# Keys ordered by block, row and lane; half of the first gathers and 26 of the first sums moved ahead

## What was changed

The key is built as block (6 bits), row of the table (17 bits), lane (7 bits), where it was block, lane, row; the pads of a block move from its first places to its last. Building the keys takes two more operations over the edge arrays for each direction, and one shift of the types. TensorE turns the sorted keys ahead of block 46 instead of block 48; VectorE does 30 halves of row stages ahead of the copy of the keys instead of 40, and the other 10 behind it. GpSimd then gathers the first 17 tiles as soon as the part of the table is stored that the key of tile 17 bounds, and the other 17 when the whole table is. ScalarE makes the first half's one-hots between the banks of block 47. In pass 0 TensorE does 26 sums ahead of the rank matmuls and of the wait for the backward weights, then one sum for each bank. The last three blocks of the table are filled beforehand by six copies of 1 MB within HBM from its start, in blocks 3 to 8.

```diff
-    SENTINEL = TOP | (NB << 24) | PAD_ROW
+    SENTINEL = TOP | (NB << 24) | (PAD_ROW << LANE_OF_BLOCK)
+    FIRST_SUMS = 26
+    EARLY_FIRST = 15
...
# SyncE
-            with sp.Fori(3, NB) as i:
+            PIECE = R * P // 2
+            def fill(n):
+                at = (NB - 3) * 2 * PIECE + n * PIECE
+                sp.dma_start(table_f[at:at + PIECE, :], table_f[n * PIECE:(n + 1) * PIECE, :]).then_inc(S["filled"], 16)
+            for n in range(6):
+                store_block(table_f, 3 + n, 3 + n, load=lambda a: fill(n) if a == 1 else None)
+            with sp.Fori(9, NB - 3) as i:
+                store_block(table_f, i, i)
+            sp.wait_ge(S["filled"], 6 * 16)
+            with sp.Fori(NB - 3, NB) as i:
                 store_block(table_f, i, i)
...
# GpSimd
+            pool.wait_ge(S["first_rows"], 1)
+            pool.sem_inc(S["gather_go"], 1)
+            needed = pool.value_load(blk_i[0:1, 0, HALF + 1:HALF + 2], min_val=16, max_val=16 * NB)
+            for a in range(2):
+                pool.wait_ge(stored[a], needed)
+            gather(table_f, 0, False, halves=(0,))
             for a in range(2):
                 pool.wait_ge(stored[a], NB * 16)
-            with pool.Fori(0, PASSES - 1) as i:
+            gather(table_f, 0, False, halves=(1,))
+            with pool.Fori(1, PASSES - 1) as i:
                 gather(table_f, i, False)
...
# ScalarE
-            project_pairs(AHEAD - 2, NB - 1, 0)
+            project_pairs(AHEAD - 2, NB - 3, 0)
+            project_out(NB - 3, NB - 2, 0)
+            def first_one_hots(k):
+                if k == 0:
+                    act.wait_ge(S["half_ready"], 1)
+                for n in range(3 * k, min(3 * k + 3, HALF)):
+                    a_.activation(onehot[:, 0, n, :], iota_f[:, :], ACT.Abs, bias=loc_f[:, 0, n:n + 1]).then_inc(S["hot_parts"], 1)
+                if k == 6:
+                    act.wait_ge(S["hot_parts"], HALF)
+                    both = onehot[:, 0, :, :].rearrange("p s n -> p (s n)")
+                    a_.activation(both, both, ACT.Relu, scale=-1.0, bias=1.0).then_inc(S["onehots_ready"], 1)
+            project_out(NB - 2, NB - 1, 1, between=first_one_hots)
             project_out(NB - 1, 0, (NB - 1) % 2)
-            for half in range(2):
-                one_hots(0, half)
+            one_hots(0, 1)
...
# VectorE
-                link(v.tensor_scalar(work_i[0][0:EP, 0:EC], ends_i[d][0:EP, :], ROW_BITS, TOP,
+                if d == 0:
+                    link(v.tensor_scalar(typ_i[0:EP, :], typ_i[0:EP, :], LANE_OF_BLOCK, None, ALU.logical_shift_left))
+                key_d = skeys_i[0:EP, d, 0:EC]
+                link(v.tensor_scalar(work_i[0][0:EP, 0:EC], ends_i[d][0:EP, :], ROW_BITS, 63 << 24,
+                                     ALU.logical_shift_left, ALU.bitwise_and),
+                     v.tensor_scalar(work_i[1][0:EP, 0:EC], ends_i[1 - d][0:EP, :], 4 + LANE_OF_BLOCK, TOP,
                                      ALU.logical_shift_left, ALU.bitwise_or),
-                     v.tensor_scalar(work_i[1][0:EP, 0:EC], ends_i[1 - d][0:EP, :], 4, None, ALU.logical_shift_left))
-                link(v.tensor_tensor(work_i[0][0:EP, 0:EC], work_i[0][0:EP, 0:EC], work_i[1][0:EP, 0:EC], ALU.bitwise_or))
-                link(v.tensor_tensor(skeys_i[0:EP, d, 0:EC], work_i[0][0:EP, 0:EC], typ_i[0:EP, :], ALU.bitwise_or))
+                     v.tensor_scalar(key_d, ends_i[d][0:EP, :], P - 1, None, ALU.bitwise_and))
+                link(v.tensor_tensor(work_i[0][0:EP, 0:EC], work_i[0][0:EP, 0:EC], work_i[1][0:EP, 0:EC], ALU.bitwise_or),
+                     v.tensor_tensor(key_d, key_d, typ_i[0:EP, :], ALU.bitwise_or))
+                link(v.tensor_tensor(key_d, key_d, work_i[0][0:EP, 0:EC], ALU.bitwise_or))
...
-            for n in range(2 * ROW_EARLY):
+            for n in range(2 * EARLY_FIRST):
                 row_half(n, skeys[:, 1, :])
...
-            for half in range(2):
-                stage_half(0, half, 5 * half)
-
-            dve.wait_ge(S["turned"], NB + 1)
+            stage_half(0, 0, 0)
+            link(v.tensor_scalar(blk_i[0:1, 0, HALF:HALF + 1], keys[0:1, HALF:HALF + 1], 11 + LANE_OF_BLOCK, (64 << 6) - 1,
+                                 ALU.logical_shift_right, ALU.bitwise_and))
+            link(v.tensor_scalar(blk_i[0:1, 0, HALF:HALF + 1], blk_i[0:1, 0, HALF:HALF + 1], float(NB - 1), 1.0, ALU.min, ALU.add))
+            link(v.tensor_scalar(blk_i[0:1, 0, HALF + 1:HALF + 2], blk_i[0:1, 0, HALF:HALF + 1], 16.0, None, ALU.mult))
+            dve.sem_inc(S["first_rows"], 1)
+            stage_half(0, 1, 5)
+            for n in range(2 * EARLY_FIRST, 2 * ROW_EARLY):
+                row_half(n, skeys[:, 1, :])
+
+            dve.wait_ge(S["turned"], HELD_AT + LANE // D + 1)
...
+                    if i == 0 and t == FIRST_SUMS - 1:
+                        rank_blocks()
...
# TensorE
-            with pe.Fori(UNROLLED // 2, (NB - 1) // 2) as j:
+            with pe.Fori(UNROLLED // 2, (NB - 3) // 2) as j:
...
-            project(NB - 1, (NB - 1) % 2)
+            for n in range(NB - 3, NB):
+                project(n, n % 2)
...
-            def forward_pass(i, odd, turn_next, between=4, tiles=TILES):
+            def forward_pass(i, odd, turn_next, between=4, tiles=TILES, ahead=2, after=None):
...
-                for t in range(2):
+                for t in range(ahead):
                     sum_tile(i, t)
+                if after is not None:
+                    after()
...
+            forward_pass(0, NB % 2, True, 1, ahead=FIRST_SUMS, after=send_ranks)
+            forward_pass(1, (1 + NB) % 2, True)
+            with pe.Fori(1, SORTED // 2) as j:
```

More of the change, by code:

```diff
@@ L20 @@
 ROW_BITS = 17
+LANE_OF_BLOCK = 7
 LANE_BITS = 11
@@ L229, in gnn_ffn_kernel @@
                  "ring_out ring_in restored wt_done wt_ready cmp_ready cnt_done loop_chain folded zeroed hid_done hid_ready "
-                 "rank_ready rank_done rank_next windows late_xh late_turned late_xt y_done y_kept "
+                 "filled first_rows rank_ready rank_done rank_next windows late_xh late_turned late_xt y_done y_kept "
                  "fin_ready gather_go blocks_go pool_const").split()
@@ L365, in _ @@
             g.iota(small_i[:, 0:8], pattern=[[0, 8]], base=0, channel_multiplier=1).then_inc(S["pool_const"], 1)
-            g.iota(pad_i[:, :], pattern=[[1, P]], base=PAD_ROW, channel_multiplier=0).then_inc(S["pool_const"], 1)
+            g.iota(pad_i[:, :], pattern=[[1 << LANE_OF_BLOCK, P]], base=PAD_ROW << LANE_OF_BLOCK, channel_multiplier=0).then_inc(S["pool_const"], 1)
             g.memset(ident[:, :], 0.0).then_inc(S["pool_const"], 1)
@@ L379, in _, with gather @@
             g.memset(grow[:, :, D:D + 1], 1.0).then_inc(S["pool_const"], 1)
-            def gather(table, i, backward, first=False, tiles=TILES):
-                for half in range(2):
+            def gather(table, i, backward, first=False, tiles=TILES, halves=(0, 1)):
+                for half in halves:
                     for t in range(min(HALF, tiles - half * HALF)):
@@ L454, in one_hots, with project_out @@
                 a_.activation(both, both, ACT.Relu, scale=-1.0, bias=1.0).then_inc(S["onehots_ready"], 1)
-            def project_out(n, following, odd, i=None, slot=None):
+            def project_out(n, following, odd, i=None, slot=None, between=None):
                 if following is not None:
@@ L468, in project_out @@
                     a_.activation(stage[:, half, at:at + 512], pj[k % 2][:, :], ACT.Copy).then_inc(S["proj_out"], 1)
+                    if between is not None:
+                        between(k)
                     if i is not None and k == 4 and following is not None:
@@ L878, in stage_half @@
                 kt = keys[:, bass.ds(i * TILES + half * HALF, HALF)]
-                v.tensor_scalar(rows_i[:, half, 0:HALF], kt, (1 << ROW_BITS) - 1, None, ALU.bitwise_and).then_inc(S["cmp_ready"], 1)
-                v.tensor_scalar(loc_i[:, half, 0:HALF], kt, ROW_BITS, P - 1, ALU.logical_shift_right, ALU.bitwise_and).then_inc(S["cmp_ready"], 1)
+                v.tensor_scalar(rows_i[:, half, 0:HALF], kt, LANE_OF_BLOCK, (1 << ROW_BITS) - 1,
+                                ALU.logical_shift_right, ALU.bitwise_and).then_inc(S["cmp_ready"], 1)
+                v.tensor_scalar(loc_i[:, half, 0:HALF], kt, P - 1, None, ALU.bitwise_and).then_inc(S["cmp_ready"], 1)
                 v.tensor_scalar(blk_i[0:1, half, 0:HALF], kt[0:1, :], 24, 63,
@@ L952, in prepare_ranks, with rank_blocks @@
                 dve.sem_inc(S["rank_ready"], 1)
+            def rank_blocks():
+                dg = has[0:NB, :, :]
                 dve.wait_ge(S["rank_done"], 1)
@@ L1341, in sum_tile, with send_ranks @@
                 te.matmul(ring[t % 4][:, 0:D + 1], onehot[:, half, s, :], rows[:, at, :], start=True, stop=True).then_inc(S["mm_done"], count)
[L1343 to L1351, removed]
-            pe.wait_ge(S["loop_in"], KC * 16)
```

(21 more changed lines are left out.)

## The computation

```python
def typed_pass(feat, W, bias, src_idx, dst_idx, etypes, norm_per_edge, n):
    proj = einsum('ni,rio->rno', feat, W)          # 16 relations: a table of 16 x 6250 rows
    m = proj[etypes, src_idx] + bias               # one row of the table gathered for each edge
    return segment_sum(m * norm_per_edge[:, None], dst_idx, num_segments=n)

x1 = layernorm(x)
out = x + 2 * (x1 @ loop_weight) + self_bias \
    + typed_pass(x1, Wf, ..., src, dst) + typed_pass(x1, Wb, ..., dst, src)   # forward, backward
# then out + ffn(layernorm(out)) on the nodes with the highest router weights
```

## The kernel as it stood

| what | before |
|---|---|
| median of three runs | 5056.6 us (5054.51 to 5058.15) |
| the profiled execution: time, span | 5059.74 us, 5058.0 us |
| mean granted clock of TensorE | 0.877 |
| busy: TensorE, VectorE, ScalarE, GpSimd | 82%, 61%, 44%, 63% |
| sort of the first keys done | 643.1 us |
| early part of the second sort, 80 operations of VectorE in 52.23 us | 643.2 to 695.4 us |
| projection of a block in the forward table, between two transposes | 13.95 us |
| busy by stretch, 0 to 650 us: TensorE, VectorE | 629.04, 604.84 us |
| gathers (indirect DMA issues of GpSimd) from table_f; from table_b | 1659; 833 and 730 |
| mean of one of them on GpSimd | 971 ns; 949 and 949 ns |
| chain of waits over the span, largest lines | projection (L1282) 17%, sums (L1341) 16%, gather issue (L397) 14%, gather landing 13% |

### Profiler output for the unedited kernel

The page is one execution under the profiler, slowest core; times in us unless marked ns, Lnnn a source line. Parts: engine busy times, 40 slices in busy tenths (PEclk is TensorE's granted clock), DMA queues, the critical chain, the costliest instruction groups (busy, mean ns, idle before and its releaser), DMA issues.

```text
span 5058.0 us, 74006 instructions
## 1 busy us (share of the span) xinstructions
PE 4172.0 (82%) x13090; PEld 2328.8 (46%) x13090; DVE 3087.9 (61%) x8565; ACT 2249.5 (44%) x5149; POOL 3187.1 (63%) x3338
## 2 busy tenths in 40 slices
PE   8999988777777877878887688888888888888883
PEld 4444435444444444444444355555555555555552
DVE  7999967665666666777543455555545455554555
ACT  3444444444444444435444444444444444444440
POOL 0000017777777777777777777777777777777771
PEclk9999999999999999999999787777777777777775
DMA  6333344444444454445554633333333333333333
GB/s 202 152 152 151 149 169 152 152 152 154 152 145 153 158 158 157 150 157 159 170 166 152 150 99 104 105 105 105 105 105 105 105 105 105 105 105 105 105 104 70
DMA packets 222251, 676.74 MB, mean 134 GB/s; under 512 B 59461, under 2 KB 90243, under 8 KB 197050
## 3 DMA queue, kind: packets, MB, share of 16 engines
q0 software_dynamic: 159264, 435.11, 30.9%
q1 hardware_dynamic: 62874, 240.59, 12.2%
HBM read 460.93 MB, written 214.54 MB: 134 GB/s over the span
## 4 chain that ended last, share of the span: by engine, by line
PE 39%; DMA 23%; POOL 17%; issue 10%; DVE 7%; DVEq 2%; POOLq 1%; ACT 1%; SPq 0%; ACTq 0%
PE bank L1282 17%; PE bank L1341 16%; POOL g_mem L397 14%; DMA g_mem<-table_f,rows_i 13%; DMA stage<-table_b,rows_i 4%; DMA g_mem<-table_b,rows_i 4%; DVE acc_mem L921 3%; POOL stage L397 3%; PE bank L1415 2%; PE bank L1408 2%; DMA w_mem<-table_b,rows_i 1%; DVE h_mem L725 1%; DVEq L911 1%; ACT oh_mem L451 0%; DVEq L921 0%
## 5 line engine op out<-in xcount | busy, mean ns | idle before, releaser
L921 DVE TENSOR_TENSOR acc_mem<-bank,acc_mem 128x257 f32 x3318 | 1410.8, 425 | 1764.5 <-PE bank L1341 1266.3
L1341 PE MATMUL bank<-g_mem,oh_mem 128*128 128x257 f32 x4984 | 1879.1, 486 | 610.0 <-DMA g_mem<-table_f,rows_i 309.1
L397 POOL DMA_INDIRECT g_mem<-table_f,rows_i x1659 | 1610.4, 971 | 1146.4 <-issue 891.1
L1341 PEld LDWEIGHTS bank<-g_mem,oh_mem 128*128 128x128 f32 x4984 | 956.1, 224 | 1635.1 <-DVE acc_mem L921 766.0
L1282 PE MATMUL bank<-w_mem,xts 128*128 128x512 f32 x3136 | 1450.1, 602 | 8.6 <-ACT stage L468 8.1
L451 ACT ACTIVATE oh_mem<-iota_f,loc_f 128x128 f32<-128x128 f32 x3332 | 993.2, 388 | 592.0 <-DVE loc_f L889 592.0
L468 ACT ACTIVATE stage<-bank 128x512 f32<-128x512 f32 x784 | 461.6, 594 | 1290.3 <-PE bank L1282 1277.8
L397 POOL DMA_INDIRECT g_mem<-table_b,rows_i x833 | 790.8, 949 | 261.5 <-issue 181.9
L1282 PEld LDWEIGHTS bank<-w_mem,xts 128*128 128x128 f32 x3136 | 597.0, 194 | 576.1 <-issue 543.6
L397 POOL DMA_INDIRECT stage<-table_b,rows_i x730 | 692.6, 949 | 222.4 <-issue 153.5
L1341 PE MATMUL bank<-stage,oh_mem 128*128 128x257 f32 x1460 | 467.9, 419 | 95.5 <-DMA stage<-table_b,rows_i 50.0
(11 more groups left out here) (231 smaller groups left out, 1891.3 us busy)
## 6 DMA issues: line engine op xcount, KB each, us to landing
table_f<-stage SPq DMA_DIRECT2D x98, 1024.0 KB, 3.9
table_b<-stage SPq DMA_DIRECT2D x98, 1024.0 KB, 4.4
g_mem<-table_f,rows_i POOLq DMA_INDIRECT x1659, 2.8
g_mem<-table_b,rows_i POOLq DMA_INDIRECT x833, 2.7
stage<-table_b,rows_i POOLq DMA_INDIRECT x730, 2.8
out<-h_mem SPq DMA_DIRECT2D x48, 128.0 KB, 1.7
w_mem<-in_wf SPq DMA_DIRECT2D x4, 1024.0 KB, 9.8
w_mem<-in_wb SPq DMA_DIRECT2D x2, 2048.0 KB, 13.7
```

Of the source, the lines that this page charges most:

```text
L397: g.indirect_dma_start(rows[:, s, 0:D], None, table, bass.IndirectOffsetOnAxis(rows_i[:, half, t:t + 1], 0)).then_inc(done, 16)
L921: v.tensor_tensor(to, ring[t % 4][:, 0:D + 1], to, ALU.add).then_inc(S["added"], count)
L1341: te.matmul(ring[t % 4][:, 0:D + 1], onehot[:, half, s, :], rows[:, at, :], start=True, stop=True).then_inc(S["mm_done"], count)
```

## A guess before measuring

GpSimd's gathers, 1.27 us each in the steady stretch, were taken to set the pace. 21.3 - 1.5 - 1 - 0.5, about 18 us off 5056.6, gave 5038 us, with 5025 to 5050 in 8 cases of 10.

## Timing with the edit

New time over old: 0.9979, so close to no change.

The changed kernel takes 5047.39 us, the median of 20 runs (5044.05 to 5050.72); the kernel before took 5058.04 us beside it (20 runs, 5054.38 to 5063.9). The ratio is 0.9979 with a 95% interval of 0.9973 to 0.9985, so 7.6 to 13.7 us are gained, 10.7 by the medians.

The account below looks back on a forecast made before the run.

Parts of the forecast that it names:

- GpSimd sets the pace, so 17 gathers are worth 17 x 1.25 = 21.3 us: Start of the gather queue: GpSimd starts tile 17 near 734 us instead of tile 0 at 732, gaining 21.3 us.
- The early gathers need the early sums: Pass 0: the gain lasts only if TensorE frees slots in time; 26 sums fill its wait for weights until 750.18 us.
- the seam: Pass 0 to pass 1: weights near 751 us, eight sums left beside eight banks, pass 1 near 773 us; costs 1 us.
- 1 to 2 us lost to the turned keys and the one-hots among the last banks: Last banks of the projection: turned keys and one-hots take 1 to 2 us off the gain, 1.5 in the sum.
- The keys near 693 us, seventeen gathers ended near 715 us, hidden behind the projection: Before the table is stored: sort ends some 7 us later, keys ready near 693 us, 17 gathers end near 715, hidden.
- The fill copies cost nothing to 3 us: Blocks 3 to 8: the copies that fill the table's end may cost nothing to 3 us; 0.5 in the sum.
- The way to the slower side: All 3222 gathers: row-ordered keys crowd reads in HBM, 0.02 us more each, time near 5103 us; chance of slower 0.07.

## Looking back

### Why the forecast had the direction right and the gain too large

**The main cause.** (Gathers, tiles and sums are numbered from 0; the lead of a gather is how much earlier it starts than in the kernel before.) The gain comes from GpSimd's queue of gathers, which takes 1.25 us for each and sets the pace of all passes: 17 of them now run under the projection, and 26 sums ahead of the backward weights free their slots. The forecast added up to 18 us, 5038 us in all; the measured 5047.4 us lie inside its range of 5025 to 5050 by the width of that range and not by the sum. The gain comes to 10.7 us and not to about 20, because at the end of pass 0 TensorE frees the slots of pass 1 too late. The lead of gather 44 is 21.2 us, that of gather 50 is 11.3 us. With VectorE's sort taken from between the 26 additions and ScalarE's one-hots of pass 1 spread over the banks, the lead at gather 50 was 18.8 us and the kernel took 5036.4 us, 20.2 us under the kernel before (0.9945 to 0.9973).

**GpSimd sets the pace, so 17 gathers are worth 17 x 1.25 = 21.3 us.** Right. Gather 44 came 21.2 us earlier, and in the kernel with both edits the time fell by 20.2 us. The Trainium skill ("DMA: Bandwidth & Descriptors", section "SWDGE vs HWDGE vs iDMA") says that descriptors of DMAs issued from GpSimd are computed by code on GpSimd's own cores; by that the time of an issue is work of the engine and not waiting, and the trace agrees, with 0.95 us busy for each gather and 0.30 us between two that wait for nothing.

**The early gathers need the early sums.** Right. With the 17 gathers early and no sum ahead of the weights, GpSimd stood idle for 32.18 us ahead of gather 17, and the kernel took 5053.4 us, no measurable gain (0.9986 to 1.0004).

**TensorE can start the banks of pass 0 when the weights land, near 751 us, so that the seam costs 1 us.** This is the step that failed: the seam was put at 1 us and took 9.9. The forecast had the 26 sums limited by the gathers until about 747 us. It left out that VectorE puts a sort half of 1.42 us behind every third addition, which makes three sums take 2.95 us; so the sums of the 17 tiles that lay ready could not run ahead of the gathers behind them. The last addition ended at 757.25 us, the ranks behind it at 761.5, and TensorE began at 761.60, 8.4 us behind the landed weights (753.2, 2 us later than forecast). With the sort moved out of the 26 additions it began at 755.29 us, gather 50 came 5.5 us earlier and the kernel took 5041.3 us. The limit of 747 us was short as well: without the sort the last addition still began at 751.9 us, because the gathers landed late beside the load of the weights (number 23, issued at 741.25, held its sum until 748.85). The second part is ScalarE: its 7.1 us of one-hots behind the fifth bank kept the last bank and sum 33 back. With them spread, gather 50 came 4.3 us earlier, and the kernel took 5040.9 us. What each of the two parts is worth in time, some 5 us, is less sure than what both are, as each interval overlaps that of the changed kernel. The forecast had pass 1 start near 773 us; it started at 785.7.

**1 to 2 us lost to the turned keys and the one-hots among the last banks.** The size was right, the place wrong. The second half of the gathers starts 1.75 us late, but the projection is late by 1.9 us long before its last blocks: at 120 us a histogram matmul between two banks waits 2.40 us for VectorE's longer key build. The turned keys only change places, and the one-hots fit between the banks. The kernel before with nothing but the new key order shows the same 2.40 us and the same late first gather, and was 2.5 to 11.6 us slower.

**The keys near 693 us, seventeen gathers ended near 715 us, hidden behind the projection.** Right within 5 us: the copied keys were there at 693.3 us and the gathers ended at 719.5, ahead of the last bank at 728. The accumulator was cleared at 722.6 us, 7.6 us earlier than before (forecast: 5) and ahead of the last bank too.

**The fill copies cost nothing to 3 us.** No cost shows: the projection has the same delay of 1.9 us at the end with them as the kernel with the key order alone has without them (first gather behind the stored table at 734.1 and 734.3 us).

**The way to the slower side, reads that crowd as the keys are ordered by row, 0.02 us for each gather.** Not seen in that size: 315 gathers in the same steady 400 us, before and after (the forecast counted 3222 gathers in all, one group short; there are 3318). The kernel before with the new key order alone was at most 11.6 us slower, 0.0035 us for each gather. What stays open is a part of the 7 us by which it was slower by the medians: in its trace the first gather was 1.9 us late and the last 3.3 us.

### What to carry to other kernels

When the engine that sets the pace gets a head start, follow the slot that it will want next over the end of the head start, with the side jobs of every other engine in that stretch counted in: a sort step or a batch of one-hots that is free in a steady pass isn't free where the additions have to catch up. To learn what the head start is worth, compare the start of the same numbered instruction in both traces; the lead of gather 17, 44 and 50 told where the gain was made and where half of it was lost, which the two times alone could not. The size of a gain still comes from the medians: with the sort moved away the lead grew by 5.5 us at gather 50, but at the last gather of the one traced execution it was 12.9 us, against 14.4 in the changed kernel. An operation added far ahead of the change can be on the path too, if an in-order engine has a small dependent matmul between its long ones.

### What the runs showed of the hardware

The gathers and the load of the weights share the DMA engines. With gathers running beside it, the second of the two weight DMAs (2 MB each) landed 19.1 us after its issue in the changed kernel; in the kernel before, whose first gathers run beside it too, 18.0 us; in the kernel with the 17 early gathers but no sum ahead of the weights, GpSimd was idle in that stretch and it took 13.6 us. The last lines of the view of the weights' tile, of the kernel before, of the changed kernel and of that one:

```profile
DMA to landing us min/median/max: 9.3/13.7/18.0
```

```profile
DMA to landing us min/median/max: 10.0/14.5/19.1
```

```profile
DMA to landing us min/median/max: 8.1/10.9/13.6
```

So that kernel's projection could start at 750.62 us, where it started at 753.76 before. A gather queue that stands still for the sake of a slot can thus bring a load forward; here it gave 3.1 us. It goes the other way as well: with the sort moved away, gather 23 held its sum for 7.6 us behind its issue while the weights were loading, where 2.8 us from issue to landing is the measure of the steady stretch. The Trainium skill ("DMA: Bandwidth & Descriptors", section "Issuing engines are not separate DMA queues") says that DMAs of all issuing engines run on the same 16 DMA engines and interleave; these landings agree.

TensorE's granted clock falls in the gap, though there is work in it. Windows of the changed kernel (length, busy time of TensorE, its weight loads, VectorE, ScalarE and GpSimd, then the granted clock, DMA share and GB/s):

```profile
735.00:745.00 10.00, 6.17 (x19) 2.83 (x20) 8.70 (x25) 1.86 (x3) 7.56 (x9) 1.00 1.04 344
752.00:760.00 8.00, 2.75 (x8) 1.27 (x6) 7.07 (x25) 0.00 (x0) 6.17 (x6) 0.71 0.35 104
760.00:766.00 6.00, 5.21 (x16) 2.83 (x17) 0.91 (x5) 0.60 (x1) 4.50 (x5) 0.62 0.36 99
766.00:772.00 6.00, 6.00 (x18) 3.23 (x17) 2.28 (x7) 1.65 (x3) 4.00 (x5) 1.00 0.33 99
```

At 735 to 745 us, with TensorE busy for 6.17 of 10 us, the clock was full (2.4 GHz); in 752 to 760, where it was busy for 2.75 of 8 us, it fell to the lower level (1.2 GHz) for a part of the time, and the first bank behind it took 3.29 us from its start to its sum (761.60 to 764.89) where a later one takes 1.72. So the first bank cost 1.6 us on top of the wait. Earlier ranks did not save it: with the sort moved away TensorE was busy for 5.76 of 8 us in the same 752 to 760, the granted clock was 0.50 there, and the first bank took 3.58 us. The Trainium skill ("TensorE: Matmul & The Clock Gate", section "Part 1: The HAM clock gate (the "warmup" mystery)") says that the lower clock is the default and that activity releases it; the rows agree, as the clock was full again in 766 to 772, with TensorE busy throughout.
